# Routing with stationary weights: a changed router in the experts block, with unread matmuls, and a seventh state buffer

### Which function is being tuned?

```python
rms = jnp.sqrt(jnp.mean(xf * xf, axis=-1, keepdims=True) + EPS)
xn = xf / rms * norm_weight                      # xf: the layer-normed x
logits = xn @ router_weight.T + router_bias      # 16 experts
probs = softmax(logits)
_, idx = jax.lax.top_k(logits.T, top_k)          # 512 tokens for each expert
xe = xn[idx]
h = gelu(einsum('ecd,efd->ecf', xe, fc1_weight) + fc1_bias)
y = einsum('ecf,edf->ecd', h, fc2_weight) + fc2_bias
# scattered back to the tokens, weighted by probs over the sum of the chosen probs
```

### What was edited?

The router's weights lie in a wide tile of zeros, so that a 128-column slice of it, as the stationary operand, puts the logits of a chunk on 16 of the partitions; two matmuls a chunk move 512 tokens each, and all chunks add up in two PSUM banks with experts on partitions. The bias is added in one pass; the logits are turned back for the softmax, two counting rounds later. ScalarE writes the normed rows by scale and shift; x has four buffers; the loops are unrolled; the weights are loaded after four chunks of x, the bias by eight small transfers. Unread matmuls of zeros are put between chunks, before the first list and after it. Digits and masks are made within the router. In the state-space block the ring of states grows from six to seven, two gates move to other steps, and two Silu passes change places.

```diff
+    XB = 4
-        w_router = sb("w_router", [P, KD, E])
+        w_router = sb("w_router", [P, KD, 2 * P - E])
-            xt = routing.enter_context(nc.sbuf_tensor(tag + "xt", [P, 2, TB, D], F32))
+            xt = routing.enter_context(nc.sbuf_tensor(tag + "xt", [P, XB, TB, D], F32))
...
-            with eng.Fori(2, NCH // 2 - 1) as i:
-                step(Place(i, 0), None)
-                step(Place(i, 1), None)
+            for k in range(-1, NCH + 2):
...
+            for c in range(XB):
+                eng.dma_start(xt[:, c], x_chunks[c]).then_inc(x_loaded[c], 16)
+            eng.wait_ge(router_zero, 1)
+            eng.dma_start(w_router[:, :, P - E:P], w["f_router"].rearrange("(k p) e -> p k e", p=P)).then_inc(weights_in, 16)
+            eng.dma_start(normw[:, :], w["f_norm"]).then_inc(weights_in, 16)
+            for j in range(NJ):
+                eng.dma_start(b_router[j * E:j * E + E, :], w["f_router_b"].rearrange("(e o) -> e o", o=1)).then_inc(weights_in, 16)
...
+            def rows_stage(c):
+                eng.wait_ge(scale_ready, c.n + 1)
...
+                for t in range(TB):
+                    ins = eng.activation(xn[:, c.parity, t], xt[:, c.n % XB, t], ACT.Identity,
+                                         bias=hshift[:, c.parity, t:t + 1], scale=hscale[:, c.parity, t:t + 1])
+                ins.then_inc(rows_ready, 1)
             def router(at, k):
+                if in_router(k, 0):
+                    rows_stage(at)
                 if in_router(k, -1):
                     turned_stage(at.shift(-1))
...
-                for t in range(TB):
-                    for kb in range(KD):
-                        mm = eng.matmul(ps_y[:, c.parity, t * E:t * E + E], xcols[:, c.parity, kb, t * P:t * P + P],
-                                        w_router[:, kb], start=kb == 0, stop=kb == KD - 1)
+                at_e = P - E - E * c.pair
+                for kb in range(KD):
+                    mm = eng.matmul(ring[:, c.parity], w_router[:, kb, at_e:at_e + P], xcols[:, c.parity, kb],
+                                    start=c.pair == 0 and kb == 0, stop=c.pair == NJ - 1 and kb == KD - 1,
+                                    skip_group_check=True)
+            def keep_warm(n):
+                for _ in range(n):
+                    eng.matmul(ring[:, RING - 1, :], warm[:, 0:P], warm[:, :], start=True, stop=True)
             def router(at, k):
                 if in_router(k, 0):
                     turn(at)
+                    keep_warm(2)
                 if in_router(k, -1):
                     route(at.shift(-1))
+                    keep_warm(2)
...
+            eng.wait_ge(hot_hi_ready, 1)
+            keep_warm(16)
             listed(0, RING - 1)
             eng.wait_ge(list_read, 1)
+            keep_warm(40)
...
+            eng.wait_ge(logits_done, NCH)
+            eng.tensor_scalar(by_e[:, :], ring[:, 0:2].rearrange("p a b -> p (a b)"), b_router[:, 0:1], None,
+                              ALU.add).then_inc(by_e_ready, 1)
...
-    RING = 6
+    RING = 7
...
-             17: (("gate", 0, 1),), 18: (("gate", 1, 0),), 20: (("xdbl", 0, 0), ("gate", 2, 1)), 21: (("gate", 3, 1),),
-             22: (("delta", 0, 1),), 23: (("delta", 1, 1),), 24: (("delta", 2, 1),), 25: (("b", 0, 1), ("delta", 3, 0)),
+             17: (("gate", 0, 1),), 18: (("gate", 1, 0),), 19: (("gate", 2, 1),), 20: (("xdbl", 0, 0),),
+             22: (("delta", 0, 1),), 23: (("delta", 1, 1),), 24: (("delta", 2, 1), ("gate", 3, 0)), 25: (("b", 0, 1), ("delta", 3, 0)),
```

More of the change, by code:

```diff
@@ L552, in experts_block @@
         ident = sb("ident", [P, P])
+        warm = sb("warm", [P, CH], BF16)
         stats = sb("stats", [P, TB, 6])
@@ L558, in experts_block @@
         inv2 = sb("inv2", [P, 2, TB])
-        hscale = sb("hscale", [P, TB])
-        w_router = sb("w_router", [P, KD, E])
-        b_router = sb("b_router", [P, E])
+        hscale = sb("hscale", [P, 2, TB])
+        hshift = sb("hshift", [P, 2, TB])
+        w_router = sb("w_router", [P, KD, 2 * P - E])
+        b_router = sb("b_router", [P, 1])
         normw = sb("normw", [P, KD])
@@ L630, in experts_block @@
         weights_in, consts, ident0 = sem("weights_in"), sem("consts"), sem("ident0")
-        x_loaded = [sem("x_loaded0"), sem("x_loaded1")]
+        x_loaded = [sem(f"x_loaded{n}") for n in range(XB)]
         rows_stored = [sem("rows_stored0"), sem("rows_stored1")]
@@ L634, in experts_block @@
         stats_ready, std_ready, rows_ready = sem("stats_ready"), sem("std_ready"), sem("rows_ready")
-        tr_done, tr_read, logits_done, logits_read = sem("tr_done"), sem("tr_read"), sem("logits_done"), sem("logits_read")
+        scale_ready, router_zero, warm_set = sem("scale_ready"), sem("router_zero"), sem("warm_set")
+        by_e_ready, logits_turned, logits_copied = sem("by_e_ready"), sem("logits_turned"), sem("logits_copied")
+        NWEIGHTS = 2 + NJ
+        tr_done, tr_read, logits_done = sem("tr_done"), sem("tr_read"), sem("logits_done")
         soft, exp_in, exp_done = sem("soft"), sem("exp_in"), sem("exp_done")
-        by_e_done, counts_in, counts_out = sem("by_e_done"), sem("counts_in"), sem("counts_out")
+        counts_in, counts_out = sem("counts_in"), sem("counts_out")
         sel = sem("sel")
@@ L672, in router_steps @@
         def router_steps(eng, step):
-            for k in range(-1, 4):
-                step(Place(k // 2, k % 2), k)
-            with eng.Fori(2, NCH // 2 - 1) as i:
-                step(Place(i, 0), None)
-                step(Place(i, 1), None)
-            for k in range(NCH - 2, NCH + 2):
+            for k in range(-1, NCH + 2):
                 step(Place(k // 2, k % 2), k)
@@ L691, in _ @@
         def _(eng):
-            eng.dma_start(w_router[:, :, :], w["f_router"].rearrange("(k p) e -> p k e", p=P)).then_inc(weights_in, 16)
-            eng.dma_start(b_router[:, :], w["f_router_b"].partition_broadcast(P)).then_inc(weights_in, 16)
+            for c in range(XB):
+                eng.dma_start(xt[:, c], x_chunks[c]).then_inc(x_loaded[c], 16)
+            eng.wait_ge(router_zero, 1)
+            eng.dma_start(w_router[:, :, P - E:P], w["f_router"].rearrange("(k p) e -> p k e", p=P)).then_inc(weights_in, 16)
             eng.dma_start(normw[:, :], w["f_norm"]).then_inc(weights_in, 16)
[L695 to L708, removed]
+            for j in range(NJ):
+                eng.dma_start(b_router[j * E:j * E + E, :], w["f_router_b"].rearrange("(e o) -> e o", o=1)).then_inc(weights_in, 16)
+            for c in range(NCH):
+                eng.wait_ge(rows_ready, c + 1)
+                eng.dma_start(rows_chunks[c], xn[:, c % 2]).then_inc(rows_stored[c % 2], 16)
+                if c + XB < NCH:
+                    eng.dma_start(xt[:, c % XB], x_chunks[c + XB]).then_inc(x_loaded[c % XB], 16)
             def list_round(g):
@@ L741, in _ @@
         def _(eng):
+            eng.memset(w_router[:, :, :], 0.0).then_inc(router_zero, 1)
             eng.memset(ident[:, :], 0.0).then_inc(ident0, 1)
@@ L745, in _ @@
                               base=0, pattern=[[-1, P]], channel_multiplier=1).then_inc(consts, 1)
+            eng.memset(warm[:, :], 0.0).then_inc(warm_set, 1)
             eng.memset(zero1[:, :], 0.0).then_inc(consts, 1)
@@ L802, in _ @@
         def _(eng):
-            eng.wait_ge(weights_in, 16 * 3)
+            eng.wait_ge(weights_in, 16 * NWEIGHTS)
             def std_stage(c):
@@ L814, in turned_stage @@
                     eng.activation(xcols[:, c.parity, q], ps_tr[:, q], ACT.Copy, scale=normw[:, q:q + 1]).then_inc(tr_read, 1)
+            def rows_stage(c):
+                eng.wait_ge(scale_ready, c.n + 1)
+                if c.n >= 2:
+                    eng.wait_ge(rows_stored[c.parity], 16 * c.pair)
+                    eng.wait_ge(tr_done, KD * (c.n - 1))
+                for t in range(TB):
+                    ins = eng.activation(xn[:, c.parity, t], xt[:, c.n % XB, t], ACT.Identity,
+                                         bias=hshift[:, c.parity, t:t + 1], scale=hscale[:, c.parity, t:t + 1])
+                ins.then_inc(rows_ready, 1)
             def router(at, k):
+                if in_router(k, 0):
+                    rows_stage(at)
                 if in_router(k, -1):
@@ L822, in _ @@
             router_steps(eng, router)
+            eng.wait_ge(logits_turned, 1)
+            eng.activation(logits[:, :, :].rearrange("p t e -> p (t e)"), ps_y[:, :, :].rearrange("p a b -> p (a b)"),
+                           ACT.Copy).then_inc(logits_copied, 1)
             eng.wait_ge(exp_in, 1)
@@ L848, in _ @@
             eng.wait_ge(consts, 1)
-            eng.wait_ge(weights_in, 16 * 3)
+            eng.wait_ge(warm_set, 1)
+            eng.wait_ge(weights_in, 16 * NWEIGHTS)
             def turn(c):
@@ L861, in route @@
                 eng.wait_ge(tr_read, KD * c.n + KD)
-                c.wait(eng, logits_read, c.n - 1)
-                for t in range(TB):
```

(73 more changed lines are left out.)

### Where does the old version spend its time?

One profiled execution on the slowest core, in us unless ns is written; L12 is line 12 of the kernel. 1 busy time (PEld: TensorE's weight loads), 2 busy tenths in 40 slices (PEclk: granted clock), 3 DMA queues, 4 the chain that ended last, 5 costly groups with the idle time before them and its releaser, 6 DMA issues. The chain is left out here.

```text
span 4154.3 us, 44270 instructions
## 1 busy us (share of the span) xinstructions
PE 3545.6 (85%) x14682; PEld 2297.6 (55%) x14682; DVE 2714.6 (65%) x4086; ACT 1901.7 (46%) x2906; POOL 2291.7 (55%) x1270
## 2 busy tenths in 40 slices
PE   6999999881999977888988888888888867279998
PEld 3555555570666643555555555555555556256665
DVE  5555555378531116889899999998998995854111
ACT  3333333220221216777777777777777752012121
POOL 1111111000654515999999999999999990045553
PEclk8999999955999988889998999998999976589999
DMA  1010110160344440000000000000000005224443
GB/s 65 31 31 30 37 38 20 31 199 3 84 128 101 122 132 19 6 16 16 11 6 16 16 16 16 16 16 16 16 16 11 3 9 155 66 54 126 105 121 69
DMA packets 199866, 206.65 MB, mean 50 GB/s; under 512 B 40064, under 2 KB 186368, under 8 KB 199696
## 3 DMA queue, kind: packets, MB, share of 16 engines
q1 hardware_dynamic: 171024, 169.87, 13.1%
q0 software_dynamic: 28672, 34.63, 4.9%
HBM read 153.01 MB, written 51.45 MB: 49 GB/s over the span
## 5 line engine op out<-in xcount | busy, mean ns | idle before, releaser
L1447 POOL TENSOR_TENSOR b_hc<-b_du,b_b_all 128x1024 f32<-128x1024 f32 x512 | 1198.1, 2364 | 117.3 <-PE b_ps_y L1760 103.4
L1592 ACT ACTIVATE b_ps_a<-b_delta,b_a_log 128x512 f32<-128x512 f32 x1024 | 687.9, 690 | 255.6 <-DVE b_hc L1866 251.3
L1760 PEld LDWEIGHTS b_ps_y<-b_ident,b_hc 128*128 128x128 f32 x4096 | 547.2, 157 | 198.5 <-issue 89.2
L1866 DVE TENSOR_TENSOR_SCAN b_hc<-b_ps_a,b_carry,b_hc 128x512 f32<-128x512 f32 x512 | 625.2, 1269 | 45.9 <-ACT b_ps_a L1592 26.5
L1760 PE MATMUL b_ps_y<-b_ident,b_hc 128*128 128x128 f32 x4096 | 616.9, 301 | 32.8 <-POOL b_hc L1457 32.8
L1866 DVE TENSOR_TENSOR_SCAN b_hc<-b_ps_a,b_hc 128x512 f32<-128x512 f32 x512 | 608.0, 1216 | 50.0 <-ACT b_ps_a L1592 28.7
L1881 DVE TENSOR_TENSOR b_hc<-b_hc,b_ps_c 128x1024 f32<-128x1024 f32 x352 | 423.1, 1202 | 52.6 <-PE b_ps_c L1767 51.8
L231 POOL TENSOR_TENSOR a_sq<-a_hs 128x1024 f32<-128x1024 f32 x16 | 30.9, 1934 | 674.2 <-DVE a_hs L506 674.2
L1457 POOL TENSOR_TENSOR b_hc<-b_hc,b_c_some 128x1024 f32<-128x1024 f32 x160 | 378.3, 2364 | 7.1 <-DVE b_carry L1872 3.7
L370 PE MATMUL a_ring<-a_h,a_w_mlp 128*128 128x512 f32 x768 | 344.4, 597 | 5.7 <-DVE a_h L477 5.7
L1666 PE MATMUL b_side<-b_xin,b_diag_conv 128*128 128x512 f32 x512 | 243.6, 599 | 4.5 <-ACT b_xin L1489 2.1
(11 more groups left out here) (381 smaller groups left out, 5788.5 us busy)
## 6 DMA issues: line engine op xcount, KB each, us to landing
f_w<-in_f_w SPq DMA_DIRECT2D x32, 1024.0 KB, 7.2
g_w<-in_f_w SPq DMA_DIRECT2D x32, 1024.0 KB, 7.2
b_xr<-x SPq DMA_DIRECT2D x17, 512.0 KB, 4.4
a_xt<-in_x SPq DMA_DIRECT2D x16, 512.0 KB, 3.9
a_xr<-in_x SPq DMA_DIRECT2D x16, 512.0 KB, 4.6
x<-a_yt SPq DMA_DIRECT2D x16, 512.0 KB, 3.2
f_xt<-x SPq DMA_DIRECT2D x16, 512.0 KB, 4.5
rows_tab<-f_xn SPq DMA_DIRECT2D x16, 512.0 KB, 3.2
```

The costliest lines, as they stand in the source:

```text
L1447: eng.tensor_tensor(hc[:, u % RING], du[:, Hu % 2, 2 * i:2 * i + 2], b_all[:, n].unsqueeze(1).broadcast_to([P, 2, CH]), ALU.mult).then_inc ...
L1592: eng.activation(ps_a[:, q % BANKS], delta[:, H % 2, 2 * i + j], ACT.Exp, scale=a_log[:, 2 * i + j, n:n + 1]).then_inc(a_ready, 1)
L1760: mm = eng.matmul(ps_y[:, t, j * P:j * P + P], hc[:, m % RING, j, t * P:t * P + P], ident[:, :], start=False, stop=m % NS == NS - 1, is_tr ...
L1866: eng.tensor_tensor_scan(h, ps_a[:, (2 * m + j) % BANKS], h, first, ALU.mult, ALU.add).then_inc(scanned, 1)
```

### How fast was the old version?

| | before |
|---|---|
| time, median of 3 | 4158.99 us |
| profiled execution's own time | 4156.07 us |
| its span | 4154.3 us |
| TensorE matmul busy | 3545.6 us (85%) |
| VectorE busy | 2714.6 us (65%) |
| GpSimd busy | 2291.7 us (55%) |
| ScalarE busy | 1901.7 us (46%) |
| mean granted clock of TensorE | 0.891 |
| first router (f_) and selection | about 831 to 1050 us of the span |
| second router (g_) and selection | about 3450 to 3670 us of the span |

### What happened to the run time?

The edit saved 1.1% of the run time.

The changed kernel takes 4106.26 us (median of 4, 4098.31 to 4112.54); the kernel before, measured beside it, takes 4154.24 us (4147.16 to 4159.36). The ratio is 0.9885 with a 95% interval of 0.9856 to 0.9913. The traced executions differ by 55.1 us (spans 4154.3 and 4099.2 us), 7 us more than the medians, within what single executions of either kernel scatter.

A forecast was written before the change was run, and what follows sets the result against it. The prediction took TensorE at the lower clock to bound the routers, then a ScalarE loop of about 4.0 us a chunk. Savings of 44 us in two experts blocks and 23 us in the state-space block gave 4092 us, range 4045 to 4138.

The forecast's parts named there:

- TensorE at the lower clock set the pace, and matmuls of 512 columns would lift it: Experts blocks' routers: TensorE, busy 19.56 of 20 us at clock 0.50, sets the pace; dense 512-column matmuls may raise the clock.
- Then the loop through ScalarE ends last, at about 4.0 us: Router chunk: four row passes at 408 ns, two 682 ns evictions, 0.2 us square root and VectorE's scale step, about 4.0 us.
- A chunk is about 2.8 us of TensorE at the upper level: Router: 8 transposes, 2 router matmuls of 512 columns and 4 unread bf16 ones take TensorE about 2.8 us a chunk.
- Sixteen chunks save 17 us: Router of each experts block: sixteen chunks at the new, shorter period save about 17 us.
- The router's end saves 7 us: Router's end: no logits additions, no turning before the selection, digits and masks made earlier; about 7 us saved.
- Warming the first list and expert saves 3 us: After the router in each experts block: the warmed first list and first expert save about 3 us.
- Weights behind four loads start VectorE 5 us later: Router's start: weights queued behind four x loads start VectorE about 5 us later, a cost.
- 22 us a block: Each experts block: net saving of 22 us after the late weights, 44 us for two blocks.
- The state-space block gives 23 us: State-space block: seventh buffer and moved gates cut GpSimd's 103.4 us and VectorE's 38.6 us waits; 23 us counted.
- The other side, 4180 us, with the clock left at 0.50: Whole kernel: clock stays 0.50, chunk about 5.6 us of TensorE, state-space gives nothing; about 4180 us, chance of slower 0.06.

### Why was the prediction right, and where it missed?

The kernel was forecast at 4092 us and took 4106.26, 48 us less than the kernel before, where 67 were forecast. The main cause of the measured gain is the router's period, which fell from 5.34 to 4.03 us a chunk: TensorE came to the upper clock, and two other bounds that lay close to it were moved along with it. From the first row pass of a router to its last are 81.5 and 81.1 us in the two blocks before and 62.0 us in both after; the two experts blocks together gave 39.2 of the 55.1 us between the traces.

- **TensorE at the lower clock set the pace, and matmuls of 512 columns would lift it.** Right. The granted clock went from 0.50 to 1.00 within the router. The Trainium skill ("TensorE: Matmul & The Clock Gate", "What's actually happening") says that the throttled clock is the default and that activity releases it; the trace agrees at the second router's start, 0.50 and then 0.86 and 1.00, while TensorE's busy time in the profile does not tell it, as the old router had 0.50 at 19.56 us of 20. With the old matmuls of 16 columns put back and no unread ones the clock stayed at 0.50 and the kernel took 4168.94 us, 62.7 us more than the changed one. The prediction left open whether the useful or the unread matmuls lift it: without any unread matmul the kernel took 4105.82 us against 4106.26, so the useful ones suffice. On TensorE the new form gains by the clock alone: a chunk's router matmuls took 1.88 us in the new form and 1.85 in the old at 1.00, and 3.35 and 3.43 us at or near 0.50; the 1.85 us are from the kernel with the old matmuls and unread ones between them, where the clock went up and down.
- **Then the loop through ScalarE ends last, at about 4.0 us.** Right: 3.98 us from rows to rows. Its terms were off and nearly cancelled, which is luck: four row passes took about 2.0 us, not the 1.6 us of four VectorE passes of 408 ns, two evictions 1.2 us, not 1.4, and the wait for VectorE's scale step 0.66 us, where the sum leaves about 0.8. The Trainium skill ("ScalarE: Activation LUTs", "Rules for kernel authors") gives about 0.3 us for an activation with a pointer bias and 0.83 ns per element; the estimate from it for 256 elements is 0.51 us, and the 2.08 us that four passes took, 0.52 each, agree.
- **A chunk is about 2.8 us of TensorE at the upper level.** Too low: it took each record of an f32 matmul for a whole one, and there are two of each, so the two router matmuls took 1.88 us and not 0.9. (For the same reason the old router had 8 matmuls a chunk, not 16.) With the unread ones a chunk is 3.7 us (18.61 us of 20 busy at a period of 3.98 us), without them 2.9 (14.36 of 20). 3.7 us is still under ScalarE's 3.98, so the sum did not feel it, but it is a margin of 0.3 us, not 1.2.
- **Sixteen chunks save 17 us.** It was 19.6 us in the second block, over 15 periods, because a chunk before took 5.34 us on their mean and not the 5.1 us that were read.
- **The router's end saves 7 us.** It was 4.3 us in the second block. The last chunk still goes through rows, turn, copies and matmuls one after the other, its row passes are slower on ScalarE, and unread matmuls stand between (without them 0.8 us less).
- **Warming the first list and expert saves 3 us.** From the first expert's turn to the second's it was 2.3 us in the second block; in the first block it was a loss of 0.5 us (18.2 us before, 18.7 after). In the other kernels with the same unread matmuls one block gained, or the other, or both, and why is open. In the kernel's time nothing of it is seen.
- **Weights behind four loads start VectorE 5 us later.** It was 4.9 us.
- **22 us a block.** It was 21.4 us in the second and 17.8 us in the first; 2.8 of the 3.6 us between them are the first expert. That 21.4 comes so near to 22 is in part luck: the router's chunks gave more than forecast, its end less.
- **The state-space block gives 23 us.** This term was mis-sized: 14.9 us between the two traces, and 6.9 us by the times when that block alone was put back (4113.15 us, with intervals that overlap). The step that failed was to count waits of engines that wait in a ring as time: GpSimd's wait for freed buffers fell from 103.4 to 38.5 us and VectorE's for GpSimd from 38.6 to 8.1 us, but VectorE's wait for ScalarE rose from 55 to 105.7 us. With the seventh buffer and the old gates it was 62.6 us, so the new gates brought that rise. Whether the buffer alone makes the gain stays open: that kernel ran in 4095.08 to 4113.04 us, but in its one trace the block took 1919.2 us, as with six buffers, against 1906.1 us with the new gates.
- **The other side, 4180 us, with the clock left at 0.50.** It did not come, since the clock rose.

What the prediction did not see is how many bounds lay side by side. It named TensorE's 5.1 us; VectorE's round and the loads were as near. With rows put back on VectorE alone the kernel took 4130.38 us and a period 5.05 us; with two buffers of x alone 4142.29 us and 5.47 us, VectorE waiting 25.5 us for loads in one router; with the old router matmuls, and no unread ones, 4168.94 us and 5.86 us. These losses, 24, 36 and 63 us, add up to far more than the 39 us of both experts blocks: a period is the largest of its bounds, and it comes to 4.03 us only when all three have moved. Rows on ScalarE and four buffers without the new matmuls are even slower than the kernel before (4168.94 against 4153.92 us): VectorE, which adds the bias ahead of the next statistics there, waits for the router matmuls, 3.02 us and 1.26 us by turns, and the late weights stay.

### What carries over to other kernels?

Before an engine at its limit is relieved, work out the period of every other loop through the stage, loads and buffers among them; relief is worth only the distance to the next bound, and of several parts each may be needed, as here, where rows on ScalarE and four buffers without the new matmuls made the kernel slower. Unread matmuls are to be tried only after the useful ones are in their dense form, and by leaving them out of the finished kernel: here the times show nothing of them (4106.26 us with, 4105.82 without). Waits of engines that feed each other in a ring are no measure of a gain: here a seventh buffer and new gates took 64.9 us of GpSimd's wait away, and VectorE's wait for ScalarE grew by 50.7.

### What did the runs show of the hardware that was not expected?

TensorE was busy for 19.56 of 20 us with router matmuls of 16 columns and yet had a granted clock of 0.50; with the 512-column form it had 1.00 while it was busy for only 14.36 of 20 us. At 1.00 the two forms cost it the same for a chunk: 1.85 us for 16 records of 16 columns, 1.88 us for 4 records of 512. A normed row pass of 128 x 256 f32 costs about 0.52 us on ScalarE and 0.35 us on VectorE (2.08 and 1.38 us for four), and moving it to the slower engine still gained 24 us, because it left the engine that had no room.
